# Queries and keys turned at 192 columns: two heads share a 32-row tile, and the query is written twice with the other head's rows zeroed

## Chip, cores and metric

The kernel runs on one core of a Trainium2 chip. The metric is the device time of one execution in microseconds (us), lower is better. TensorE is called PE, VectorE DVE, ScalarE ACT, GpSimd POOL and the queue engine SP, as the profile does.

## What is computed

One block of a small language model: 16 sequences of 128 tokens, width 192. Five embeddings and two time encodings are added and normalised, then comes attention with 12 heads of 16 columns, where each head's query and key are divided by their own root mean square, and then a mixture of 16 experts, of which each token takes one, with at most 64 tokens of a sequence for an expert. All of it is in float32. The part that the change touches:

```python
qkv = x @ qkv_w.T + qkv_b
qkv = qkv.reshape(B, N, 3, H, D).transpose(2, 0, 3, 1, 4)      # H = 12, D = 16
q, k, v = (qkv[0], qkv[1], qkv[2])
q = rms_norm(q, q_norm_w)
k = rms_norm(k, k_norm_w)
w = jnp.einsum('bhnd,bhmd->bhnm', q, k) * scale
w = jax.nn.softmax(w, axis=-1)
out = jnp.einsum('bhnm,bhmd->bhnd', w, v)
out = out.transpose(0, 2, 1, 3).reshape(B, N, C)
return out @ proj_w.T + proj_b
```

## The kernel before

The 16 sequences go through in 8 pairs (`NPAIR`); `u` is 0 or 1, the sequence within the pair. Each engine runs a function per turn (`pe_turn`, `act_turn`, `dve_turn`, `pool_turn`), 12 turns in all, written out by hand: in turn `t` the embedding of pair `t`, the projections of pair `t-1`, the scores of pair `t-2` and the output of pair `t-3` are in work. The order in these functions is the order in which the engine works, and semaphores hold the engines together. Turns 3 to 9 hold the bulk of the attention. After the last turn the tokens are sorted into lists by expert, and 20 tiles of 128 tokens go through the experts, until 342.4 us.

Within a pair the query and key take this way. PE multiplies (`qk`, lines 1332 and 1333) into `psum_q[u]`. ACT squares (`squared`, L632), DVE sums the squares (`sqr`, L974), takes the root of 48 columns in eight small steps (`hn`) and multiplies (`mu`, L1002). `mu` writes `qk_pad[u]`: 24 heads of 32 columns, the upper 16 of each being zeros that `blanks` wrote at the start (L891). PE turns them by float32 transposes against the identity, 96 columns (three heads) at a time: `tk` (L1365) four for the key, `tq` (L1373) four for the query. ACT copies the turned key (`kT_in`, L644, 96x512) and the turned query with the norm weights as a scale for each row (`qT_in`, L651, 96x512). So each head has its own 32 rows by 128 columns in `kT` and `qT`.

Then come two passes over the scores. `gs` (L1389) multiplies the 12 heads, each on one of three groups of 32 rows of PE, into the three banks of `psum_s`; DVE takes the largest score of each row and head (`gd`, L1010, a reduction of 1536 columns); PE turns the result (`tg`, L1395), ACT copies it negated (`guard_in`, L656), and PE multiplies again the other way round (`sT`, L1403) and subtracts the maximum by twelve small multiplications (`sub`, L1412). ACT takes the exponential (`exp_scores`, L661), and PE multiplies by the values (`at`, L1428). `psum_s` is shared by the two sequences: `gs` of one waits for the exponential of the other.

The order around the change: on PE, `tq(t-1, 0)`, `tk(t-1, 0)`, `tp(t-2, 1)` (L1436), `to(t-2, 0)` (L1326, L1327), `gs(t-1, 0)`, `tk(t-1, 1)`, `tq(t-1, 1)` stand at the end of a turn; the next begins with `to(·, 1)`, the two `pr` (the output projection, L1332 and L1333 with 192 columns), `tg(·, 0)`, `sT(·, 0)`, `sub(·, 0)`, then `tx` (L1342) and `tn` (L1326), then `gs(·, 1)`. On ACT, `values` (L638), `pv_in(·, 1)` (L670), `qT_in(·, 0)`, `kT_in(·, 0)` end a turn; the next has `oT_in(·, 0)` (L675), `kT_in(·, 1)`, `oT_in(·, 1)`, `guard_in(·, 0)`, `qT_in(·, 1)`, `xn_in` (L604), `exp_scores(·, 0)`. `xn_in` writes the normalised rows of the next pair, which `tx` turns. On DVE, `rs` (L1029) adds the output projection to the residual, and `sc3` (L1054) stands ahead of the second `gd`. In some turns PE also runs `keep` (L1469), matmuls whose result nobody reads. In its turn 8 DVE runs `place(0)` (L1121), which ranks the first eight sequences; PE is then at the end of its turn 7, and its `at(·, 1)` waits for that. Below, turns are counted by PE: turn `t` is the one that holds `gs(t-2, 1)`.

Of the kernel before, what the change touches and what calls it, by code (L numbers as in the profile page):

```python
# [70 lines left out]
def tower_kernel(nc, t, out):  # L71
    assert NBLK == 80 and NTILE == 20
    ctx = ExitStack()
    with ctx:
        def sb(name, shape, dt=F32):
            return ctx.enter_context(nc.sbuf_tensor(name, shape, dt))
# [32 lines left out]
        arena(8 * D)  # L109
        qk_pad = [arena(2 * HEADS * HPAD) for _ in range(2)]  # L110
        arena(WCOL - 4 * HEADS * HPAD)
        turned = arena(4 * CHUNKS * P)
        kT, qT = ([turned[:, (2 * k + u) * CHUNKS * P:(2 * k + u + 1) * CHUNKS * P] for u in range(2)] for k in range(2))
        terms_0 = turned[:, 0:8 * D].rearrange("p (k u d) -> p k u d", k=4, u=2)
# [55 lines left out]
        wrapped = shared[:, 2 * D + 5 * NSEQ:2 * D + 10 * NSEQ].rearrange("p (k n) -> p k n", k=5)  # L170
        qk_norm = sb("qk_norm", [GW, 2])
        qk_scale = sb("qk_scale", [GW, 1])
        mhalf = sb("mhalf", [P, 2, 2])
# [425 lines left out]
        def _(act):  # L599
# [41 lines left out]
            def kT_in(i, u):  # L641
                act.wait_ge(sem(f"p_kT{u}"), i + 1)
                freed(act, sem(f"p_sT{u}"), i)
                S.copy(kT[u][0:GW, :], (psum_t, psum_q[1])[u][0:GW, :]).then_inc(sem(f"kT{u}"), 1)  # L644

            def qT_in(i, u):
                act.wait_ge(sem(f"p_qT{u}"), i + 1)
                freed(act, sem(f"p_sT{u}"), i)
                if i == 0:
                    act.wait_ge(sem("qk_scale"), 1)  # L650
                S.activation(qT[u][0:GW, :], (psum_q[0], psum_t)[u][0:GW, :], ACT.Copy, scale=qk_scale[0:GW, 0:1]).then_inc(sem(f"qT{u}"), 1)  # L651

# [163 lines left out]
        def _(dve):  # L816
# [72 lines left out]
            def blanks():  # L889
                for u in range(2):  # L890
                    V.memset(qk_pad[u], 0.0).then_inc(sem("ones"), 1)  # L891
                for u in range(2):
                    V.memset(guard16[u][:, :], 0.0).then_inc(sem("ones"), 1)
                for u in range(2):
                    V.memset(squares[u][:, :, HD:HD + 1], RMS_EPS * HD).then_inc(sem("ones"), 1)
# [26 lines left out]
            def scale_in():  # L922
                dve.wait_ge(sem("const"), 16 * N_CONST)
                V.scalar_tensor_tensor(qk_scale[:, :], qk_norm[:, 0:1], HD ** 0.5 / ROOT_GAIN ** 2, qk_norm[:, 1:2], ALU.mult, ALU.mult).then_inc(sem("qk_scale"), 1)

# [71 lines left out]
            def mu(i, u):  # L997
                dve.wait_ge(sem("root"), 8 * i + 8)
                dve.wait_ge(sem(f"sq{u}"), i + 1)
                freed(dve, sem(f"p_kT{u}"), i)  # L1000
                freed(dve, sem(f"p_qT{u}"), i)
                V.tensor_tensor(qk_pad[u].rearrange("p (h d) -> p h d", d=HPAD)[:, :, 0:HD],  # L1002
                                psum_q[u][:, 0:2 * D].rearrange("p (h d) -> p h d", d=HD),
                                rs_qk[:, u, :].unsqueeze(2).broadcast_to([P, 2 * HEADS, HD]), ALU.mult).then_inc(sem(f"qk{u}"), 1)
# [219 lines left out]
            fraction(6)  # L1224
            dve.wait_ge(sem("ones"), 11)
            turns(dve_turn)
# [94 lines left out]
        def _(pe):  # L1321
# [38 lines left out]
            def tk(i, u):  # L1360
                pe.wait_ge(sem(f"qk{u}"), i + 1)
                if u == 0:
                    pe.wait_ge(sem("v"), i + 1)
                for c in range(CHUNKS):
                    last = T.transpose((psum_t, psum_q[1])[u][0:GW, c * P:(c + 1) * P], k_pad(u)[:, c * GW:(c + 1) * GW], ident[:, :])  # L1365
                last.then_inc(sem(f"p_kT{u}"), 1)

            def tq(i, u):
                pe.wait_ge(sem(f"qk{u}"), i + 1)
                if u == 1:  # L1370
                    pe.wait_ge(sem("kT0"), i + 1)
                for c in range(CHUNKS):
                    last = T.transpose((psum_q[0], psum_t)[u][0:GW, c * P:(c + 1) * P], qk_pad[u][:, c * GW:(c + 1) * GW], ident[:, :])  # L1373
                last.then_inc(sem(f"p_qT{u}"), 1)

            def gs(i, u):

                pe.wait_ge(sem(f"kT{u}"), i + 1)
                pe.wait_ge(sem(f"qT{u}"), i + 1)
                if i == 0:  # L1380
                    pe.wait_ge(sem("linear"), NPAIR - 1)
                if u == 0:
                    freed(pe, sem("probs1"), i)
                else:
                    pe.wait_ge(sem("probs0"), i + 1)
                for h in range(HEADS):
                    c, g = divmod(h, GROUPS)
                    rows_ = slice(g * HPAD, (g + 1) * HPAD)
                    last = T.matmul(psum_s[:, g, c * P:(c + 1) * P], qT[u][rows_, c * P:(c + 1) * P],  # L1389
                                    kT[u][rows_, c * P:(c + 1) * P], start=True, stop=True)  # L1390
                last.then_inc(sem(f"p_guard{u}"), 1)
# [5 lines left out]
            def sT(i, u):  # L1397

                pe.wait_ge(sem(f"guard{u}"), i + 1)
                for h in range(HEADS):  # L1400
                    c, g = divmod(h, GROUPS)
                    rows_ = slice(g * HPAD, (g + 1) * HPAD)
                    T.matmul(psum_s[:, g, c * P:(c + 1) * P], kT[u][rows_, c * P:(c + 1) * P],  # L1403
                             qT[u][rows_, c * P:(c + 1) * P], start=c == 0, stop=False)
# [11 lines left out]
            def at(i, u):  # L1416
# [262 lines left out]
```

## Time and profile before

| | us |
|---|---|
| three runs | 343.57, 344.88, 345.27 |
| median | 344.88 |
| the profiled execution | 344.49 |
| its span, first to last instruction | 342.4 |
| from the first `gs` to the last `gs` | 45.2 to 186.3 |

| engine | busy us | share of the span |
|---|---|---|
| PE matmul | 298.7 | 87% |
| DVE | 251.9 | 74% |
| POOL | 190.7 | 56% |
| ACT | 185.3 | 54% |

The busy shares are means over three stages (embedding, attention, experts) with limits of their own. What the change is worth has to be read from the turns of the attention, where no engine is idle for long and work passes between PE, ACT and DVE several times a turn. A row of the timeline gives start and duration; instructions of one engine overlap, so the step from one start to the next is shorter than the duration.

### The profile page before, as it was taken

What the parts mean: (1) busy time and instruction counts of PE and PEld (TensorE: products, weight loads), DVE (VectorE), ACT (ScalarE), POOL (GpSimd) and SP (SyncE); (2) the same over time, 40 slices, a digit from 0 to 9 for tenths busy, and PEclk for the clock granted to TensorE, in tenths of its full rate; (3) what the DMA queues carried; (4) which work ended last, traced back from release to release, by engine and by line L of the source; (5) the groups of instructions that cost most, each with busy time, mean ns of one, the idle gap of its engine ahead of it and who ended that gap; (6) DMA issues with size and microseconds to landing.
All of it is one profiled execution on the core that took longest, in us unless ns stands there. A gap on an engine that the chain in (4) does not pass through costs nothing.

```text
span 342.4 us, 9905 instructions
## 1 busy us (share of the span) xinstructions
PE 298.7 (87%) x3785; PEld 194.4 (57%) x3785; DVE 251.9 (74%) x733; ACT 185.3 (54%) x320; POOL 190.7 (56%) x179
## 2 busy tenths in 40 slices
PE   8975999999999999997999851799999999999960
PEld 3422566878687777766777530344555556555540
DVE  7757798789889898799867768400368988989930
ACT  2614384565666656564665420033767777778730
POOL 5778668878868773120361073725437667676321
PEclk9565699999999999999999995699999999999996
DMA  3434963426759682822929875111211212212100
GB/s 95 106 99 102 300 164 48 62 35 145 157 121 269 137 207 41 253 79 82 266 76 244 237 206 145 46 48 39 60 31 49 62 44 60 71 44 58 49 18 0
DMA packets 35647, 37.26 MB, mean 109 GB/s; under 512 B 5790, under 2 KB 33529, under 8 KB 35598
## 3 DMA queue, kind: packets, MB, share of 16 engines
q1 hardware_dynamic: 25680, 24.20, 25.0%
q0 software_dynamic: 9344, 11.84, 17.1%
q8 instruction: 30, 0.49, 0.6%
q10 hardware_dynamic: 576, 0.59, 0.5%
q14 instruction: 17, 0.14, 0.1%
HBM read 30.18 MB, written 6.82 MB: 108 GB/s over the span
## 4 chain that ended last, share of the span: by engine, by line
PE 52%; DVE 15%; issue 11%; ACT 7%; DVEq 5%; DMA 4%; POOL 3%; POOLq 0%; ACTq 0%
PE psum L1332 8%; PE psum L1333 7%; DVE shared L1282 7%; PE psum L1612 6%; PE psum L1389 5%; DVEq L1286 5%; PE psum L1588 5%; PE psum L1428 3%; PE psum L1469 3%; PE psum L1403 3%; PE psum L1593 2%; ACT shared L661 2%; POOL weights L413 2%; DMA weights<-pair_rows,ids 2%; PE psum L1600 2%
## 5 line engine op out<-in xcount | busy, mean ns | idle before, releaser
L1282 DVE COPY shared<-weights 128x1152 f32 x96 | 68.2, 766 | 18.7 <-issue 10.8
L575 POOL DMA_INDIRECT tower_out<-shared,oidx x20 | 25.2, 1260 | 39.3 <-DVE shared L1296 35.2
L787 ACT COPY shared<-weights 128x1152 f32 x32 | 36.8, 1153 | 0.3 <-issue 0.3
L1612 PE MATMUL psum<-shared 128*32 128x192 f32 x768 | 34.5, 328 | 2.4 <-DVE shared L1296 2.1
L1612 PEld LDWEIGHTS psum<-shared 128*32 128x32 f32 x768 | 24.7, 110 | 16.1 <-issue 12.1
L458 POOL TENSOR_TENSOR small<-small,mhalf 128x2 f32<-128x2 f32 x16 | 15.0, 935 | 30.0 <-DVE small L937 29.8
L1010 DVE TENSOR_REDUCE guard<-psum 128x12 bf16<-128x1536 f32 x16 | 28.1, 1758 | 2.0 <-PE psum L1389 1.8
L568 POOL DMA_INDIRECT shared<-token_rows,blk_token x20 | 21.7, 1085 | 9.4 <-issue 6.6
L485 POOL DMA_INDIRECT expert_lists<-tokens,slot_i x16 | 15.8, 988 | 18.4 <-DVE slot_i L1135 14.6
L762 ACT ACTIVATE shared<-psum 128x768 f32<-128x768 f32 x20 | 16.2, 812 | 18.1 <-PE psum L1593 18.1
L560 POOL DMA_INDIRECT blk_token<-expert_lists,blk_entry x20 | 20.9, 1046 | 8.4 <-issue 5.8
L1296 DVE SCALAR_TENSOR_TENSOR shared<-psum,shared 128x192 f32<-128x192 f32 x20 | 8.4, 418 | 23.1 <-PE psum L1612 21.4
L661 ACT ACTIVATE shared<-psum 128x1536 f32<-128x1536 f32 x16 | 23.1, 1445 | 2.4 <-PE psum L1412 2.2
L1588 PE MATMUL psum<-shared 128*32 128x384 f32 x256 | 24.0, 492 | 0.2 <-ACT shared L758 0.2
L1332 PE MATMUL psum<-shared 96*128 96x384 f32 (+1 forms) x64 | 24.0, 458 | 0.0
L758 ACT COPY shared<-psum 128x256 f32<-128x256 f32 x20 | 7.4, 372 | 27.6 <-PE psum L1570 27.6
L1333 PE MATMUL psum<-shared 97*128 97x384 f32 (+1 forms) x64 | 22.2, 429 | 0.0
L1389 PE MATMUL psum<-weights 32*128 32x128 f32 x384 | 18.7, 282 | 4.1 <-ACT weights L644 2.3
L1389 PEld LDWEIGHTS psum<-weights 32*128 32x128 f32 x384 | 15.8, 186 | 8.5 <-ACT weights L644 4.3
L766 ACT COPY shared<-psum 128x768 f32<-128x768 f32 x20 | 16.0, 802 | 7.5 <-PE psum L1600 7.5
L477 POOL TENSOR_TENSOR small<-small,mhalf 128x4 f32<-128x4 f32 x8 | 10.0, 1248 | 17.9 <-DVE small L1049 17.9
L1469 PE MATMUL psum<-shared 128*128 128x512 bf16 x69 | 19.2, 414 | 0.0
(215 smaller groups left out, 730.5 us busy)
## 6 DMA issues: line engine op xcount, KB each, us to landing
weights<-in_wo SPq DMA_DIRECT2D x16, 576.0 KB, 7.3
weights<-in_wi SPq DMA_DIRECT2D x32, 192.0 KB, 4.9
weights<-in_wi SPq DMA_DIRECT2D x32, 96.0 KB, 5.4
token_rows<-shared SPq DMA_DIRECT2D x14, 192.5 KB
tower_out<-shared SPq DMA_DIRECT2D x14, 96.0 KB
token_rows<-shared ACTq DMA_DIRECT2D x2, 192.5 KB, 5.7
blk_token<-expert_lists,blk_entry POOLq DMA_INDIRECT x20, 2.4
shared<-token_rows,blk_token POOLq DMA_INDIRECT x20, 3.2
```

The source lines that it names most:

```text
L568: G.indirect_dma_start(out=grow[q % 4], out_offset=None, in_=rows, in_offset=bass.IndirectOffsetOnAxis(ap=blk_token[:, q:q + 1], axis=0),) ...
L575: G.indirect_dma_start(out=out, out_offset=bass.IndirectOffsetOnAxis(ap=oidx[q % 2][:, :], axis=0), in_=res[q % 2], in_offset=None, bounds ...
L661: S.activation(probsT[u], psum_s.rearrange("p b c -> p (b c)"), ACT.Exp).then_inc(sem(f"probs{u}"), 1)
L787: S.copy(w_now[NB - 1][:, lo:hi], weights[:, bass.ds(last_at[q % 2] + lo, hi - lo)]).then_inc(sem(("wi_last", "wo_last")[part]), 1)
L1010: V.tensor_reduce(guard16[u][:, :].rearrange("p (g c) -> p g c", c=HPAD)[:, :, 0:CHUNKS], psum_s.rearrange("p g (c m) -> p g c m", m=P), A ...
L1282: V.tensor_copy(w_now[k][:, lo:hi], weights[:, bass.ds(at[q % 3][k] + lo, hi - lo)]).then_inc(sem(("wi_now", "wo_now")[part]), 1)
L1332: T.matmul(dst, xt[0:HALF, 0:P], w[0:HALF, 0, start:start + width], start=True, stop=False)
L1333: return T.matmul(dst, xt[0:k1, P:2 * P], w[0:k1, 1, start:start + width], start=False, stop=True)
L1389: last = T.matmul(psum_s[:, g, c * P:(c + 1) * P], qT[u][rows_, c * P:(c + 1) * P], kT[u][rows_, c * P:(c + 1) * P], start=True, stop=True)
L1469: T.matmul(bank, warm16[:, 0:P], warm16[:, :], start=True, stop=True)
L1588: T.matmul(hid_ps[k * BT:(k + 1) * BT, b, :], gT[:, b * P + k * BT:b * P + (k + 1) * BT], w[k][:, b * WI2:(b + 1) * WI2], start=True, stop ...
L1612: last = T.matmul(psum[q % 2][k * BT:(k + 1) * BT, 3, 0:D], hidT[:, c * P + k * BT:c * P + (k + 1) * BT], w[k][:, WI_COLS + c * D:WI_COLS ...
```

## The change

The zero columns go. `mu` writes the 384 columns of query and key as they are. A transpose of 96 columns now turns six heads instead of three, so `tk` and `tq` have two transposes each (`KCUTS` = 2), and a tile of 32 rows holds an even head in rows 0 to 15 and an odd head in rows 16 to 31. `kT` holds both heads' keys, 256 columns instead of 512. The query is written twice from the same PSUM columns, by two activations with two columns of `qk_scale`: one is zero in the odd heads' rows, the other in the even heads'. So a product over 32 rows has one head's terms and zeros. `gs` and `sT` have 12 multiplications as before, on the same places of `psum_s` in the same order of columns and row groups; what changes is which head stands there, and `at` picks its columns accordingly. The two memsets of 768 columns at the start go, and the waits on `qT` count two activations.

```diff
-        qk_pad = [arena(2 * HEADS * HPAD) for _ in range(2)]
+        qk_rows = [arena(2 * HEADS * HPAD)[:, 0:2 * D] for _ in range(2)]
...
-                S.copy(kT[u][0:GW, :], (psum_t, psum_q[1])[u][0:GW, :]).then_inc(sem(f"kT{u}"), 1)
+                S.copy(kT[u][0:GW, :], (psum_t, psum_q[1])[u][0:GW, 0:KCUTS * P]).then_inc(sem(f"kT{u}"), 1)
...
-                S.activation(qT[u][0:GW, :], (psum_q[0], psum_t)[u][0:GW, :], ACT.Copy, scale=qk_scale[0:GW, 0:1]).then_inc(sem(f"qT{u}"), 1)
+                for odd in range(2):
+                    S.activation(qT[u][0:GW, odd * KCUTS * P:(odd + 1) * KCUTS * P], (psum_q[0], psum_t)[u][0:GW, 0:KCUTS * P],
+                                 ACT.Copy, scale=qk_scale[0:GW, odd:odd + 1]).then_inc(sem(f"qT{u}"), 1)
...
-                for u in range(2):
-                    V.memset(qk_pad[u], 0.0).then_inc(sem("ones"), 1)
...
-                V.tensor_tensor(qk_pad[u].rearrange("p (h d) -> p h d", d=HPAD)[:, :, 0:HD],
+                V.tensor_tensor(qk_rows[u].rearrange("p (h d) -> p h d", d=HD),
...
-                for c in range(CHUNKS):
-                    last = T.transpose((psum_t, psum_q[1])[u][0:GW, c * P:(c + 1) * P], k_pad(u)[:, c * GW:(c + 1) * GW], ident[:, :])
+                for c in range(KCUTS):
+                    last = T.transpose((psum_t, psum_q[1])[u][0:GW, c * P:(c + 1) * P], qk_rows[u][:, D + c * GW:D + (c + 1) * GW], ident[:, :])
...
-                for c in range(CHUNKS):
-                    last = T.transpose((psum_q[0], psum_t)[u][0:GW, c * P:(c + 1) * P], qk_pad[u][:, c * GW:(c + 1) * GW], ident[:, :])
+                for c in range(KCUTS):
+                    last = T.transpose((psum_q[0], psum_t)[u][0:GW, c * P:(c + 1) * P], qk_rows[u][:, c * GW:(c + 1) * GW], ident[:, :])
...
-                for h in range(HEADS):
-                    c, g = divmod(h, GROUPS)
+                for h in by_tile:
+                    g, k, odd = tile_of(h)
+                    c = odd * KCUTS + k
                     rows_ = slice(g * HPAD, (g + 1) * HPAD)
                     last = T.matmul(psum_s[:, g, c * P:(c + 1) * P], qT[u][rows_, c * P:(c + 1) * P],
-                                    kT[u][rows_, c * P:(c + 1) * P], start=True, stop=True)
+                                    kT[u][rows_, k * P:(k + 1) * P], start=True, stop=True)
```

On PE, at the seam of two turns, the kernel before has these rows (L1373 is `tq`, L1365 `tk`, L1436 `tp`, L1326 and L1327 `to`, L1389 `gs`; xN is the number of instructions in a row):

```order
94 L1428 MATMUL psum<-shared,weights 32x128 x12
95 L1436 MATMUL psum<-ident,shared 128x128 x3
96 L1373 MATMUL psum<-ident,weights 96x128 x4
97 L1365 MATMUL psum<-ident,weights 96x128 x4
98 L1436 MATMUL psum<-ident,shared 128x128 x3
99 L1326 MATMUL psum<-ident,shared 96x128
100 L1327 MATMUL psum<-ident,shared 96x128
101 L1389 MATMUL psum<-weights 128x128 x12
102 L1365 MATMUL psum<-ident,weights 96x128 x4
103 L1373 MATMUL psum<-ident,weights 96x128 x4
104 L1326 MATMUL psum<-ident,shared 96x128
```

The changed kernel has these (L1378 is now `tq`, L1370 `tk`, L1444 `tp`, L1328 and L1329 `to`, L1395 `gs`):

```order
94 L1436 MATMUL psum<-shared,weights 32x128 x12
95 L1444 MATMUL psum<-ident,shared 128x128 x3
96 L1378 MATMUL psum<-ident,weights 96x128 x2
97 L1370 MATMUL psum<-ident,weights 96x128 x2
98 L1444 MATMUL psum<-ident,shared 128x128 x3
99 L1328 MATMUL psum<-ident,shared 96x128
100 L1329 MATMUL psum<-ident,shared 96x128
101 L1395 MATMUL psum<-weights 128x128 x12
102 L1370 MATMUL psum<-ident,weights 96x128 x2
103 L1378 MATMUL psum<-ident,weights 96x128 x2
104 L1328 MATMUL psum<-ident,shared 96x128
```

Nothing moves on PE: four rows lose half of their transposes, eight transposes a turn.

On ACT, over the same seam, the kernel before has (L638 `values`, L670 `pv_in`, L651 `qT_in`, L644 `kT_in`, L675 `oT_in`, L656 `guard_in`, L604 `xn_in`, L661 `exp_scores`):

```order
55 L638 COPY weights<-psum 128x24x16
56 L670 COPY shared<-psum 128x384
57 L651 ACTIVATE weights<-psum,qk_scale 96x512
58 L644 COPY weights<-psum 96x512
59 L675 COPY weights<-psum 96x256
60 L644 COPY weights<-psum 96x512
61 L675 COPY weights<-psum 96x256
62 L656 ACTIVATE guardT<-psum 96x128
63 L651 ACTIVATE weights<-psum,qk_scale 96x512
64 L604 ACTIVATE shared<-weights,small 128x192 x2
65 L661 ACTIVATE shared<-psum 128x1536
```

And the changed kernel (L654 `qT_in`, L646 `kT_in`, L679 `oT_in`, L660 `guard_in`, L606 `xn_in`, L665 `exp_scores`):

```order
57 L654 ACTIVATE weights<-psum,qk_scale 96x256 x2
58 L646 COPY weights<-psum 96x256
59 L679 COPY weights<-psum 96x256
60 L646 COPY weights<-psum 96x256
61 L679 COPY weights<-psum 96x256
62 L660 ACTIVATE guardT<-psum 96x128
63 L654 ACTIVATE weights<-psum,qk_scale 96x256 x2
64 L606 ACTIVATE shared<-weights,small 128x192 x2
65 L665 ACTIVATE shared<-psum 128x1536
```

Here too the order stands: each `qT_in` is two activations of 256 columns instead of one of 512, each `kT_in` half as wide.

## Rows read from the trace of the kernel before

**Rows 1.** Windows: stretch, busy time (instructions) of PE, PEld, DVE, ACT, POOL, granted clock, DMA.
```profile
30.00:38.00 8.00, 8.00 (x15) 3.89 (x14) 5.27 (x21) 2.22 (x4) 5.63 (x5) 0.50 0.88 226
107.87:126.42 18.55, 17.55 (x237) 14.17 (x237) 16.58 (x57) 11.93 (x27) 14.46 (x12) 1.00 0.86 201
146.04:167.17 21.13, 17.91 (x239) 14.36 (x239) 19.21 (x72) 11.91 (x27) 2.85 (x4) 1.00 0.41 115
```
**Rows 2.** Chain of waits, 99 to 121 us: start, duration, what.
```profile
100.81 1.17 PE psum L1389 x24
...
107.87 1.17 PE psum L1389 x24
...
119.34 1.17 PE psum L1389 x24
```
**Rows 3.** Timeline, ACT, turn 5: start, duration, instruction, idle before and releaser.
```profile
104.67 0.27 ACT L656 ACTIVATE guardT<-psum 96x128 bf16<-96x128 f32 x1 [1.07 <-PE psum L1395]
104.85 0.68 ACT L651 ACTIVATE weights<-psum,qk_scale 96x512 f32<-96x512 f32 x1
105.42 0.98 ACT L604 ACTIVATE shared<-weights,small 128x192 f32<-128x192 f32 x2
106.30 1.43 ACT L661 ACTIVATE shared<-psum 128x1536 f32<-128x1536 f32 x1
...
108.09 0.65 ACT L680 COPY weights<-psum 96x256 f32<-96x256 f32 x2
...
117.33 0.48 ACT L638 COPY weights<-psum 128x384 f32<-128x384 f32 x1 [1.37 <-PE psum L1428]
...
118.13 0.68 ACT L651 ACTIVATE weights<-psum,qk_scale 96x512 f32<-96x512 f32 x1
118.72 0.57 ACT L644 COPY weights<-psum 96x512 f32<-96x512 f32 x1
119.22 0.37 ACT L675 COPY weights<-psum 96x256 f32<-96x256 f32 x1
```
**Rows 4.** Timeline, PE, turn 5.
```profile
101.91 0.64 PE L1365 MATMUL psum<-ident,weights 128*96 128x128 f32 x4
102.38 0.60 PE L1373 MATMUL psum<-ident,weights 128*96 128x128 f32 x4
102.82 0.27 PE L1326 MATMUL psum<-ident,shared 128*96 128x128 f32 x1
...
104.42 0.22 PE L1395 MATMUL psum<-identb,guard 128*96 128x128 bf16 x1
...
105.56 0.40 PE L1412 MATMUL psum<-guardT,identb 4*128 4x128 bf16 x12
```
**Rows 5.** Timeline, DVE, turn 5.
```profile
102.21 1.76 DVE L1010 TENSOR_REDUCE guard<-psum 128x12 bf16<-128x1536 f32 x1
...
104.62 0.36 DVE L1029 TENSOR_TENSOR shared<-psum,weights 128x192 f32<-128x192 f32 x1 [0.31 <-PE psum L1333]
...
113.28 0.58 DVE L974 TENSOR_REDUCE ms_qk<-shared 128x24 f32<-128x408 f32 x1 [0.72 <-ACT shared L632]
```
**Rows 6.** Timeline, DVE, the start.
```profile
7.60 1.50 DVE L891 MEMSET weights<- 128x768 f32 x2
...
20.34 1.03 DVE L865 TENSOR_TENSOR weights<-weights 128x384 f32<-128x384 f32 x2 [4.46 <-DMA weights<-pair_rows,ids]
```
**Rows 7.** Timeline, PE, DVE and ACT, one row each of turns 3, 7 and 9.
```profile
68.52 1.04 PE L1469 MATMUL psum<-shared 128*128 128x512 bf16 x4
...
142.78 0.36 DVE L1029 TENSOR_TENSOR shared<-psum,weights 128x192 f32<-128x192 f32 x1 [0.36 <-PE psum L1333]
...
157.07 0.86 PE L1428 MATMUL psum<-shared,weights 128*32 128x128 f32 x24 [1.77 <-DVE shared L1121]
...
183.83 1.45 ACT L661 ACTIVATE shared<-psum 128x1536 f32<-128x1536 f32 x1 [0.48 <-PE psum L1412]
...
186.64 1.76 DVE L1010 TENSOR_REDUCE guard<-psum 128x12 bf16<-128x1536 f32 x1 [0.33 <-PE psum L1389]
```

More of the change, by code:

```diff
@@ L29 @@
 CHUNKS = HEADS // GROUPS
+KCUTS = CHUNKS // 2
 HPAD = 32
@@ L109, in tower_kernel @@
         arena(8 * D)
-        qk_pad = [arena(2 * HEADS * HPAD) for _ in range(2)]
+        qk_rows = [arena(2 * HEADS * HPAD)[:, 0:2 * D] for _ in range(2)]
         arena(WCOL - 4 * HEADS * HPAD)
         turned = arena(4 * CHUNKS * P)
-        kT, qT = ([turned[:, (2 * k + u) * CHUNKS * P:(2 * k + u + 1) * CHUNKS * P] for u in range(2)] for k in range(2))
+        qT = [turned[:, u * CHUNKS * P:(u + 1) * CHUNKS * P] for u in range(2)]
+        kT = [turned[:, (2 * CHUNKS + u * KCUTS) * P:(2 * CHUNKS + (u + 1) * KCUTS) * P] for u in range(2)]
         terms_0 = turned[:, 0:8 * D].rearrange("p (k u d) -> p k u d", k=4, u=2)
@@ L170, in tower_kernel @@
         wrapped = shared[:, 2 * D + 5 * NSEQ:2 * D + 10 * NSEQ].rearrange("p (k n) -> p k n", k=5)
-        qk_norm = sb("qk_norm", [GW, 2])
-        qk_scale = sb("qk_scale", [GW, 1])
+        qk_norm = sb("qk_norm", [GW, 3])
+        qk_scale = sb("qk_scale", [GW, 2])
         mhalf = sb("mhalf", [P, 2, 2])
@@ L923, in scale_in @@
                 dve.wait_ge(sem("const"), 16 * N_CONST)
-                V.scalar_tensor_tensor(qk_scale[:, :], qk_norm[:, 0:1], HD ** 0.5 / ROOT_GAIN ** 2, qk_norm[:, 1:2], ALU.mult, ALU.mult).then_inc(sem("qk_scale"), 1)
+                V.scalar_tensor_tensor(qk_scale[:, :], qk_norm[:, 0:2], HD ** 0.5 / ROOT_GAIN ** 2, qk_norm[:, 2:3].broadcast_to([GW, 2]), ALU.mult, ALU.mult).then_inc(sem("qk_scale"), 1)
             def variance(i, src, stats_at, mv_at, tag):
@@ L1224, in _ @@
             fraction(6)
-            dve.wait_ge(sem("ones"), 11)
+            dve.wait_ge(sem("ones"), 9)
             turns(dve_turn)
@@ L1333, in over_d, with tile_of @@
                 return T.matmul(dst, xt[0:k1, P:2 * P], w[0:k1, 1, start:start + width], start=False, stop=True)
-            def k_pad(u):
-                return qk_pad[u][:, HEADS * HPAD:]
+            by_tile = [2 * GROUPS * k + 2 * g + odd for odd in range(2) for k in range(KCUTS) for g in range(GROUPS)]
+            def tile_of(h):
+                return h % (2 * GROUPS) // 2, h // (2 * GROUPS), h % 2
             def tx(i):
                 pe.wait_ge(sem("xn"), 2 * i + 2)
-                freed(pe, sem("qT1"), i)
+                freed(pe, sem("qT1"), 2 * i)
                 for u in range(2):
@@ L1378, in gs @@
                 pe.wait_ge(sem(f"kT{u}"), i + 1)
-                pe.wait_ge(sem(f"qT{u}"), i + 1)
+                pe.wait_ge(sem(f"qT{u}"), 2 * i + 2)
                 if i == 0:
@@ L1399, in sT @@
                 pe.wait_ge(sem(f"guard{u}"), i + 1)
-                for h in range(HEADS):
-                    c, g = divmod(h, GROUPS)
+                for h in by_tile:
+                    g, k, odd = tile_of(h)
+                    c = odd * KCUTS + k
                     rows_ = slice(g * HPAD, (g + 1) * HPAD)
-                    T.matmul(psum_s[:, g, c * P:(c + 1) * P], kT[u][rows_, c * P:(c + 1) * P],
+                    T.matmul(psum_s[:, g, c * P:(c + 1) * P], kT[u][rows_, k * P:(k + 1) * P],
                              qT[u][rows_, c * P:(c + 1) * P], start=c == 0, stop=False)
@@ L1426, in at @@
                     c, g = divmod(h, P // HPAD)
-                    cut = (h % GROUPS * CHUNKS + h // GROUPS) * P
+                    tile, k, odd = tile_of(h)
+                    cut = (tile * CHUNKS + odd * KCUTS + k) * P
                     last = T.matmul(psum_m[u][g * HPAD:(g + 1) * HPAD, c * P:(c + 1) * P], v_aug[u][:, h * HPAD:(h + 1) * HPAD],
@@ L1638 @@
     ids = [a["x"], a["itok_BS_0_9999"], a["itok_BS_0_2047"], a["itok_BS_0_15"], a["itok_BS_0_3"]]
-    qk_norm = np.zeros((GROUPS, HPAD, 2), a["L0_attn_q_norm_w"].dtype)
-    qk_norm[:, :HD, 0] = a["L0_attn_q_norm_w"]
-    qk_norm[:, :HD, 1] = a["L0_attn_k_norm_w"]
+    qk_norm = np.zeros((GROUPS, 2, HD, 3), a["L0_attn_q_norm_w"].dtype)
+    qk_norm[:, 0, :, 0] = a["L0_attn_q_norm_w"]
+    qk_norm[:, 1, :, 1] = a["L0_attn_q_norm_w"]
+    qk_norm[:, :, :, 2] = a["L0_attn_k_norm_w"]
     time_w = np.zeros((4, 2 * D + 1), a[tok + "age_w"].dtype)
@@ L1664 @@
         "proj_wT": np.concatenate([a["L0_attn_proj_w"].T, a["L0_attn_proj_b"][None]]),
-        "qk_norm": qk_norm.reshape(GW, 2),
+        "qk_norm": qk_norm.reshape(GW, 3),
         "w_router": a["L0_ffn_w_router"],
```

## The prediction

> **What bounds the kernel now.** I read the busy time by stretch first, then the chain of waits of one middle turn, then the timelines of ACT, PE and DVE over it. The windows show that in a turn of 18.55 us PE is busy 17.55, DVE 16.58 and ACT 11.93, with the clock granted in full [rows 1]. No engine is full, so the turn must be a loop of hand-overs. The chain closes it: the first `gs` begins at 100.81, the second at 107.87, the next first one at 119.34 [rows 2]. The two legs have different ends.
>
> The long leg (107.87 to 119.34) is PE back to back from the second `gs` to `at(·, 1)`, until ACT, idle for 1.37 us, can start `values` at 117.33; then ACT in a row: `values`, `pv_in`, `qT_in` at 118.13, `kT_in` at 118.72 for 0.57, and `gs` starts when `kT_in` ends [rows 2, 3]. The transposes of `tq` and `tk` lie beside `values` and `pv_in` on ACT and end nothing.
>
> The short leg (100.81 to 107.87) is PE from `gs` through `tk`, `tq`, `to`, `pr` to `tg` at 104.42 (the last step of the leg's PE part); ACT waits for that 1.07 us, and then runs in a row `guard_in` 104.67, `qT_in` 104.85, `xn_in` 105.42, `exp_scores` 106.30, whose end starts the second `gs` [rows 2 to 4]. PE has its last `sub` out by 105.96 (105.56 + 0.40), so the exponential is held by ACT's own queue, not by the scores [rows 3, 4].
>
> DVE is not the bound but near: its first reduction ends at 103.97 (102.21 + 1.76), with no idle ahead of it, and it then waits 0.31 us for `pr` and 0.72 us for ACT's squares, some 1.0 us a turn [rows 5].
>
> **The change, part by part.** *Transposes.* Eight a turn go, four on the short leg. `tk` and `tq` of four take 0.47 and 0.44 from start to start (101.91, 102.38, 102.82), 0.91 in all; half of eight transposes is 0.45 us [rows 4]. I take 0.44, since the first of a group starts a little slower than the rest. `tg` can follow: `guard` is ready at 103.97 and PE would be there at 104.42 - 0.44 = 103.98, so nearly nothing of it is lost to DVE [rows 4, 5]. What PE saves at the end of the turn is covered by `values` and `pv_in` and counts zero.
>
> *The key's copy.* The trace has copies of both widths from PSUM: 0.57 for 96x512 and 0.37 for 96x256 [rows 3]. So each `kT_in` saves 0.20 us. One is on the long leg, just ahead of `gs`; the other is done while ACT waits for `tg` anyway.
>
> *The query's copies.* No row shows a scaled activation of 256 columns. From the rows of the two widths, 256 columns are worth 0.20, so one of 0.68 becomes 0.48. ACT overlaps neighbours: 0.68 long, but the next starts 0.57 or 0.59 later (104.85 to 105.42, 118.13 to 118.72), some 0.10 earlier [rows 3]. Two halves then step 0.38 each, 0.76 against 0.58, so `qT_in` costs **0.18 us more**. The bounds: zero more if a half steps 0.29, which is what two plain copies of 96x256 do (0.65 for both, less 0.37, is 0.28); 0.58 more if a half were as dear as the whole [rows 3]. I take 0.18 because the copies show a fixed part that a split pays twice. Both `qT_in` lie on the loop, one in each leg.
>
> The Trainium skill speaks against this split: "ScalarE: Activation LUTs", section "What ACT_TABLE_LOAD costs", has a fixed part for every ACTIVATE, a further one for each operand read by pointer, time by the column, and an overlap between neighbours. An estimate from that page's figures (186 + 93 + 0.833 for each column, less 93 of overlap, in ns) is 0.80 us for two halves against 0.61 for the whole, 0.19 more; rows and page agree on this within 0.01.
>
> *The rest.* `mu` writes the same 384 columns, now adjacent; the products of `gs` and `sT` are as many, as wide, and in the same order of places: zero. The two memsets are 1.50 us of DVE at 7.60, but DVE then waits 4.46 us for gathered rows until 20.34: that wait covers them, and if it were gone they would be worth up to 1.5 [rows 6]. The third column of the norm weights and the wider `scale_in` are nothing.
>
> **The sum.** In a middle turn the first `gs` moves by +0.18 - 0.20 = -0.02, and the exponential by -0.02 - 0.44 + 0.18 = **-0.28 us**. The second `gs` follows it. Turns 4 to 8 are such: 5 x 0.28 = 1.40. (Turn 7's `keep` only lengthens PE's part.)
> In turn 3 PE itself has no gap between `gs` and `gs`, because `keep` fills them [rows 7], so ACT's 0.18 is covered and the turn gains 0.02 + 0.44 = 0.46. Turn 9 has no `xn_in`, and there the exponential waits for PE's `sub`, not for ACT (0.48 us) [rows 7]: 0.46 again.
> At the end of turn 7 PE waits 1.77 us for DVE's `place`. DVE's chain up to there starts with the `rs` at 142.78, which had waited for `pr` [rows 7]; it gains the full 0.46 of PE's side, so 0.18 more than the 0.28 counted.
> In turn 2 the reduction on DVE is as late as the first `gs`, and `keep` stands before the second: I count 0.08, an estimate.
> Sum: 0.08 + 0.46 + 1.40 + 0.18 + 0.46 = 2.58 us. After the last `gs` there are no query or key turns; DVE waits 0.33 us for that `gs` [rows 7], and all that follows shifts whole. The profiled execution took 344.49 (span 342.4 and 2.1 around it): 344.49 - 2.58 = 341.9. It lay 0.4 under the median of the three runs, 344.88, from which the sum gives 342.3. I forecast between them, **342.1 us**, 0.8% faster.
>
> **The rivals.** *ACT gives it back* (slower). If a half costs e more in pairs than the whole, a middle turn moves by 2e - 0.64: 0.18 gives -0.28, **0.32 gives nothing, and above it the kernel is slower**. Turns 3 and 9 keep their 0.44 and pay e - 0.20 on the long leg. At the bound e = 0.58: middle turns +0.52 x 5, turns 3 and 9 -0.06 each, together +2.5: 347. For it: no row shows this shape, and ACT's queue does end both legs. Against it: the 0.57 and 0.37 of the copies, and 0.65 for two [rows 3]. At e between 0.26 and 0.36 the time is 343.5 to 345, no change.
>
> *Cheaper halves* (more gain). At e = 0 a middle turn would gain 0.64, but DVE's reduction then holds `tg` to about 0.45 to 0.6 in all; some 4.3 us over the turns: 340.2.
>
> *DVE takes over.* `tg` would come within 0.01 of the end of the reduction [rows 4, 5]. If DVE's chain does not move up with PE's, the 0.44 of each turn is lost into a wait for `guard`, and only turns 3 and 9 gain: about 343.7, no change. Against it: DVE's chain hangs on the squares of ACT, which hang on PE's `qk` behind the second `gs`, and it has 1.0 us to spare [rows 5].
>
> *The clock falls* (slower). PE loses 0.9 us of work a turn. At half clock the trace has a stretch of 8 us [rows 1]; one such stretch inside the turns would cost half its length, +4: 345.9. It decides if one fall comes in any turn. Against it: the clock stayed at 1.00 through the turn in which PE waited 1.77 us in one piece [rows 1, 7], and the new gaps are some tenths.
>
> *The transposes are covered* (it doesn't do what it says): if `tk` and `tq` were hidden behind DVE in all turns, nothing is left but -0.02 and +0.18: that is the no-change case of the two rivals above.
>
> **Numbers.** A measurement of this kernel tells about 0.5% (1.7 us) from no change. Forecast (340.9 to 343.1) 0.68; cheaper halves 0.06; no change, from either rival, 0.17; ACT gives it back or the clock falls 0.09. So faster 0.74, same 0.17, slower 0.09. The range 340.6 to 344.3 leaves out most of the cheapest halves, the upper end of no change and the slower cases, under 2 in 10.
>
> **What would show it.** Right: in the trace after, two rows of 96x256 of 0.48 us in `qT_in`, 0.38 apart; `kT_in` 0.37; `tk` and `tq` of two in 0.22 to 0.25; ACT still idle ahead of `guard_in` and not ahead of the exponential; turns of 18.27 us; the granted clock 1.00. Wrong: PE waiting for the reduction ahead of `tg` (DVE took over); halves of 0.55 us or more; a turn with a clock under 1.00; turns of 18.5 us with a new idle ahead of the exponential.

## The result, and the profile after

The kernel with the change takes **340.49 us** (median of 11 runs, 338.89 to 342.06), the kernel before 344.09 beside it (11 runs, 341.52 to 346.01): a ratio of 0.9889, 95% interval 0.9864 to 0.9914, so 1.1% faster. The forecast was 342.1 us with a range of 340.6 to 344.3: the sign held and so did most of the mechanism, the gain was 3.6 us where 2.6 had been summed, and the time lies 0.1 under the range. The same kernel run again (below) gave 0.9925 [0.9901, 0.9950]. A ratio leaves out runs in a slower state, over 1.5% above the fastest of their kernel: here only the two slowest of experiment 7.

The profiled execution took 338.89 us. Its page:

```profile
span 337.0 us, 9784 instructions
...
PE 292.3 (87%) x3714; PEld 187.2 (56%) x3721; DVE 250.4 (74%) x731; ACT 184.1 (55%) x336; POOL 192.2 (57%) x179
```

The windows of turns 6 and 8, as in [rows 1] (stretch, busy time of PE, PEld, DVE, ACT and POOL, granted clock, DMA):

```profile
106.08:124.23 18.15, 16.88 (x228) 13.34 (x229) 16.27 (x56) 11.70 (x29) 14.31 (x12) 1.00 0.87 204
143.44:164.11 20.67, 17.30 (x230) 13.46 (x231) 19.12 (x71) 11.70 (x29) 2.84 (x4) 1.00 0.46 120
```

Turn 6, a middle one, fell from 18.55 to 18.15 us and turn 8 from 21.13 to 20.67, both at the full clock. PE lost 0.67 us of busy time in turn 6, and 0.40 of it came off the turn. ACT, with two instructions more (29 against 27), is busy 0.23 less. The chain of waits over the same turn, which answers to [rows 2]:

```profile
106.08 1.17 PE psum L1395 x24
...
116.30 0.33 ACT weights L654
...
117.14 0.27 ACT weights L646
...
117.45 1.17 PE psum L1395 x24
118.62 0.35 PE psum L1370 x2
118.98 0.22 PE psum L1378 x2
...
122.65 1.45 ACT shared L665
...
124.23 1.17 PE psum L1395 x24
```

It is the same loop with the same ends. The long leg (second `gs` to the next first one) is 117.45 - 106.08 = 11.37 where it was 11.47, the short leg 124.23 - 117.45 = 6.78 where it was 7.08. ACT, which answers to [rows 3], on the short leg of turn 5 and the end of the long leg of turn 6:

```profile
102.73 0.27 ACT L660 ACTIVATE guardT<-psum 96x128 bf16<-96x128 f32 x1 [1.38 <-PE psum L1401]
102.90 0.82 ACT L654 ACTIVATE weights<-psum,qk_scale 96x256 f32<-96x256 f32 x2
103.62 0.98 ACT L606 ACTIVATE shared<-weights,small 128x192 f32<-128x192 f32 x2
104.49 1.44 ACT L665 ACTIVATE shared<-psum 128x1536 f32<-128x1536 f32 x1
...
115.93 0.48 ACT L674 COPY shared<-psum 128x384 f32<-128x384 f32 x1
116.30 0.84 ACT L654 ACTIVATE weights<-psum,qk_scale 96x256 f32<-96x256 f32 x2
117.03 0.38 ACT L646 COPY weights<-psum 96x256 f32<-96x256 f32 x1
```

The pair of `qT_in` steps 0.72 (102.90 to 103.62) and 0.73 (116.30 to 117.03) where one activation stepped 0.57 and 0.59: **the split costs 0.14 to 0.15 us, not 0.18**. `kT_in` is 0.38 for 0.57. The exponential has no idle time ahead of it and is still held by ACT's own queue. PE and DVE, which answer to [rows 4] and [rows 5]:

```profile
102.44 0.26 PE L1401 MATMUL psum<-identb,guard 128*96 128x128 bf16 x1
...
115.73 0.38 PE L1378 MATMUL psum<-ident,weights 128*96 128x128 f32 x2
...
120.63 0.22 PE L1401 MATMUL psum<-identb,guard 128*96 128x128 bf16 x1
```

```profile
20.39 1.03 DVE L869 TENSOR_TENSOR weights<-weights 128x384 f32<-128x384 f32 x2 [1.55 <-DMA weights<-pair_rows,ids]
...
96.83 0.75 DVE L1084 SCALAR_TENSOR_TENSOR shared<-shared 128x192 f32<-128x192 f32 x2 [0.31 <-DVE shared L1077]
...
100.62 1.76 DVE L1012 TENSOR_REDUCE guard<-psum 128x12 bf16<-128x1536 f32 x1
...
118.75 1.76 DVE L1012 TENSOR_REDUCE guard<-psum 128x12 bf16<-128x1536 f32 x1
```

In turn 6 the reduction ends at 120.51 (118.75 + 1.76) and `tg` starts at 120.63, so DVE does not hold PE there, but the margin is 0.12 us where it was 0.45 [rows 4, 5]. In turn 5 it is 0.06 (102.38 to 102.44), and there DVE does hold `tg`. The first DVE row is as late as in [rows 6] (20.39 against 20.34), without the memsets. The second is an idle time of 0.31 us in turn 5 that the kernel before doesn't have.

**Where the time went, turn by turn.** Second `gs` to second `gs`, from the two timelines of PE:

| turn | before | after | difference | forecast |
|---|---|---|---|---|
| 3 | 18.58 | 18.03 | -0.55 | -0.46 |
| 4 | 18.54 | 18.13 | -0.41 | -0.28 |
| 5 | 18.54 | 18.47 | -0.07 | -0.28 |
| 6 | 18.55 | 18.15 | -0.40 | -0.28 |
| 7 | 19.62 | 19.21 | -0.41 | -0.28 |
| 8 | 21.13 | 20.67 | -0.46 | -0.46 |
| 9 | 18.26 | 17.71 | -0.55 | -0.46 |
| sum | 133.22 | 130.37 | -2.85 | -2.50 |

The idle time of 0.31 us in turn 5 is in every trace of the changed kernel, so -2.85 is what the turns gave; without it the sum would be near -3.16. The spans differ by more, 342.4 against 337.0. The second `gs` of turn 2 is 0.76 us earlier (51.45 against 52.21), and from the last `gs` to the end it is 155.18 where it was 156.97. Neither can be put down to the change: over all traces of this study that `gs` begins between 50.71 and 52.21 us in kernels with the padded tiles and between 51.45 and 52.92 in those without, and the tail takes 154.95 to 156.97 us with them and 154.51 to 156.63 without. The tail begins with a group that ran at either level of the clock, from one execution to the next; here the one of after, at the full one (before it took 2.79 us, from 220.66):

```profile
216.58 1.50 PE L1596 MATMUL psum<-weights,shared 128*32 128x384 f32 x16 [0.54 <-ACT shared L762]
```

So single spans can't be compared to a microsecond here; the turns can, to some hundredths, and the medians with their intervals.

### The profile page after: what moved, and what is told of

The parts are those of the page before. It is cut to its first block, busy times and chain, and to the rows that moved or that the text cites. A ratio compares the mean times of both kernels' runs of the same rounds, so it can differ in the third digit from the quotient of the medians.

```text
span 337.0 us, 9784 instructions
## 1 busy us (share of the span) xinstructions
PE 292.3 (87%) x3714; PEld 187.2 (56%) x3721; DVE 250.4 (74%) x731; ACT 184.1 (55%) x336; POOL 192.2 (57%) x179
## 4 chain that ended last, share of the span: by engine, by line
PE 40%; DVE 21%; issue 12%; DMA 8%; ACT 7%; DVEq 6%; POOL 4%; POOLq 0%; ACTq 0%
PE psum L1334 7%; DVE shared L1284 7%; PE psum L1335 6%; PE psum L1395 5%; DVEq L1288 5%; PE psum L1620 3%; DMA blk_token<-expert_lists,blk_entry 3%; PE psum L1596 3%; PE psum L1436 3%; PE psum L1410 3%; ACT shared L665 2%; DMA shared<-token_rows,blk_token 2%; PE psum L1477 2%; POOL weights L415 2%; ACT weights L654 2%
## 5 line engine op out<-in xcount | busy, mean ns | idle before, releaser
L570 POOL DMA_INDIRECT shared<-token_rows,blk_token x20 | 22.7, 1134 | 9.7 <-issue 6.9
L665 ACT ACTIVATE shared<-psum 128x1536 f32<-128x1536 f32 x16 | 23.1, 1446 | 2.3 <-PE psum L1419 2.0
L1395 PE MATMUL psum<-weights 32*128 32x128 f32 x384 | 18.7, 282 | 3.8 <-ACT weights L646 2.1
L1395 PEld LDWEIGHTS psum<-weights 32*128 32x128 f32 x384 | 15.8, 186 | 8.1 <-issue 4.2
L1482 PE MATMUL psum<-time_w,weights 4*128 4x385 f32 x32 | 19.9, 802 | 0.0
L1410 PE MATMUL psum<-weights 32*128 32x128 f32 x384 | 18.7, 283 | 0.0
```

The source lines that it names most:

```text
L570: G.indirect_dma_start(out=grow[q % 4], out_offset=None, in_=rows, in_offset=bass.IndirectOffsetOnAxis(ap=blk_token[:, q:q + 1], axis=0),) ...
L665: S.activation(probsT[u], psum_s.rearrange("p b c -> p (b c)"), ACT.Exp).then_inc(sem(f"probs{u}"), 1)
L1410: T.matmul(psum_s[:, g, c * P:(c + 1) * P], kT[u][rows_, k * P:(k + 1) * P], qT[u][rows_, c * P:(c + 1) * P], start=c == 0, stop=False)
```

## The experiments

Turns are counted as before: turn t holds the second `gs` of `t - 2`. "Padded" is the kernel before.

**1. The same kernel again**, without an edit.

> The changed kernel once more, for a second trace of it. The loop theory: the way from the first product of a pair to the last (gs of pair 0 to gs of pair 7) is 3.2 us shorter than in the kernel before, turns of the middle 18.1 to 18.2 us, and the rest of the gain of 3.6 us is where the clock rises in the first 45 us. The rival (the start gives a steady part): the first gs lies 0.5 us or more ahead of 45.2 even where the clock rises as late as in the kernel before. Time 340.5, ratio 0.989.

Median 340.77 us (9 runs), ratio 0.9925 [0.9901, 0.9950]. The second interval is a gain of 1.7 to 3.4 us, and the 2.85 us of the turns lie in it; the first is 3.0 to 4.7 us, and they lie 0.1 below it. Turns 3 to 7 repeat to 0.02 (18.02, 18.13, 18.46, 18.13, 19.21), but turn 8 took 21.60. Windows of that turn, and of 5 us in it:

```profile
144.28:165.88 21.60, 18.51 (x231) 14.78 (x231) 19.24 (x71) 11.90 (x29) 2.85 (x4) 0.92 0.43 115
154.00:159.00 5.00, 3.72 (x39) 3.03 (x39) 3.91 (x16) 1.95 (x5) 0.00 (x0) 0.69 0.36 119
```

The granted clock fell inside this turn. Is that the change's doing? The next run asks.

**2. The kernel before again**, without an edit.

> The kernel before once more, for a second trace. Where the clock stays at 1.00 its turns are those of the first trace (18.58, 18.47, 18.54, 18.55, 19.62, 21.13, 18.26 us between second gs and second gs), within 0.05. If the spell of half clock behind PE's wait for place in turn 7, seen in four of five traces of changed kernels, comes from the change, it is not here; if it comes in the kernel before too, the change has no part in it. No theory of mine tells which beforehand; I give 0.5 to each.

343.20 us, and its turn 8 took 22.39 where [rows 1] have 21.13, with a clock under 1.00 from about 157 to 161 us; its other turns are as before to 0.01. So the fall comes with the padded kernel too, and costs 0.9 and 1.3 us in these two traces. Whether the change makes it more frequent isn't shown: over all traces without the filling of experiment 8 it stands in four of the seven without the padded tiles and in one of the four with them.

**3. The end-of-turn and the short-leg transposes apart.** Two further transposes of the same columns come back in `tk` and in `tq`, for one tile only, beside the new copies:

```diff
+                if u == 1:
+                    for c in range(KCUTS):
+                        last = T.transpose((psum_t, psum_q[1])[u][0:GW, (KCUTS + c) * P:(KCUTS + c + 1) * P], qk_rows[u][:, D + c * GW:D + (c + 1) * GW], ident[:, :])
```

(and the same in `tq` with the query's columns). For `u == 1`, the short leg:

> The changed kernel with two more transposes in tk and in tq of the second sequence (between gs and tg). Loop theory: each middle turn is 0.44 longer, 18.55 to 18.6 instead of 18.13, all of it in the short leg (6.78 becomes 7.22). Rival, DVE's reduction holds tg now, so part of the PE work is covered: under 0.35.

342.26 us. Its chain of waits in turn 6:

```profile
108.12 1.17 PE psum L1401 x24
...
119.48 1.17 PE psum L1401 x24
...
126.69 1.17 PE psum L1401 x24
```

The long leg is 11.36, as with the change, the short leg 7.21 where the change has 6.78. Turns: 18.57, 18.64, 18.57 and 19.65 for 18.13, 18.47, 18.15 and 19.21 (turn 5, where the change's short leg waits for DVE, gets less), so **0.44 us a turn, all of it on the short leg**, as taken in the sum.

For `u == 0`, at the end of the turn:

> The changed kernel with two more transposes in tk and in tq of the first sequence (the end of the long leg). The prediction said that these are covered by values and pv_in on ACT, zero a turn. What I read from the traces since: ACT's first activation of the query then waits for tq by 0.06 us, so middle turns 18.19 to 18.21, the 0.06 in the long leg (11.36 becomes 11.42).

339.63 us. Its chain in turn 6:

```profile
106.97 1.17 PE psum L1401 x24
...
118.38 1.17 PE psum L1401 x24
...
125.15 0.90 PE psum L1401 x16
```

The long leg is 11.41 for 11.37, and the turns are 18.18, 18.48, 18.18 and 19.26: **0.03 to 0.05 more in turns 4, 6 and 7, 0.11 in turn 9**, where the forecast said none. Why turn 9 has more isn't shown. For the middle turns the reason stands in the kernel before, PE and ACT at the end of turn 6:

```profile
117.50 0.60 PE L1373 MATMUL psum<-ident,weights 128*96 128x128 f32 x4
...
117.70 0.48 ACT L670 COPY shared<-psum 128x384 f32<-128x384 f32 x1
```

`tq` ends at 118.10 and `qT_in` starts at 118.13 [rows 3], 0.43 after `pv_in` at 117.70. With two transposes `tq` ends at 116.11 (115.73 + 0.38), and `qT_in` starts at 116.30, 0.37 after `pv_in` at 115.93. So the padded `qT_in` had waited those 0.06 us for PE.

**4. The copies alone**, on the padded kernel: all sixteen transposes stay, the copies have the new sizes.

```diff
-                S.copy(kT[u][0:GW, :], (psum_t, psum_q[1])[u][0:GW, :]).then_inc(sem(f"kT{u}"), 1)
+                S.copy(kT[u][0:GW, 0:2 * P], (psum_t, psum_q[1])[u][0:GW, 0:2 * P]).then_inc(sem(f"kT{u}"), 1)
...
-                S.activation(qT[u][0:GW, :], (psum_q[0], psum_t)[u][0:GW, :], ACT.Copy, scale=qk_scale[0:GW, 0:1]).then_inc(sem(f"qT{u}"), 1)
+                for k in range(2):
+                    S.activation(qT[u][0:GW, 2 * k * P:2 * (k + 1) * P], (psum_q[0], psum_t)[u][0:GW, 2 * k * P:2 * (k + 1) * P],
+                                 ACT.Copy, scale=qk_scale[0:GW, 0:1]).then_inc(sem(f"qT{u}"), 1)
```

> The kernel before, all transposes kept, but with the key's copy of 256 columns instead of 512 and the query's as two activations of 256; half of the key tile is not written, so the scores of half the heads are not the reference's. Loop theory: long leg -0.19 + 0.15 = -0.04, short leg +0.15, so middle turns 18.65 instead of 18.54 (0.11 slower). Rival, the copies are where the gain is: faster than 18.5.

341.81 us, in an execution with a high clock at the start, so the turns decide: 18.62 (turn 4), 18.62 (6) and 19.70 (7), **0.07 to 0.08 more than before**, the long leg 0.07 shorter (11.40) and the short leg 0.15 longer (7.21). ACT in turn 6:

```profile
116.53 0.48 ACT L672 COPY shared<-psum 128x384 f32<-128x384 f32 x1
116.96 0.83 ACT L652 ACTIVATE weights<-psum,qk_scale 96x256 f32<-96x256 f32 x2
117.69 0.36 ACT L644 COPY weights<-psum 96x256 f32<-96x256 f32 x1
```

The pair steps 0.73 here too. (Half of the key tile isn't written, so this kernel serves for its times alone.) Without the transposes' gain the new copies would have made the kernel slightly slower: the change lives on PE's shorter short leg. The parts make up the whole: -0.44 (short leg) - 0.05 (end of turn) + 0.08 (copies) = -0.41, which is what a middle turn lost.

**5. One activation instead of two**, which reads the 256 columns twice and writes 512:

```diff
-                for odd in range(2):
-                    S.activation(qT[u][0:GW, odd * KCUTS * P:(odd + 1) * KCUTS * P], (psum_q[0], psum_t)[u][0:GW, 0:KCUTS * P],
-                                 ACT.Copy, scale=qk_scale[0:GW, odd:odd + 1]).then_inc(sem(f"qT{u}"), 1)
+                S.activation(qT[u][0:GW, :].rearrange("p (o c) -> p o c", o=2),
+                             (psum_q[0], psum_t)[u][0:GW, 0:KCUTS * P].unsqueeze(1).broadcast_to([GW, 2, KCUTS * P]),
+                             ACT.Copy, scale=qk_scale[0:GW, 0:1]).then_inc(sem(f"qT{u}"), 1)
```

> The changed kernel with the query copied by one activation of 512 columns, which reads the 256 turned columns twice with one scale; so both halves hold the same head's query, and the odd heads' scores are not the reference's. It takes away the price of the split, 0.15 us in each leg of a turn. Loop theory with ACT as the end of both legs: 0.29 a turn, some 2 us less than the changed kernel (338.5, ratio 0.983). Rival, DVE's reduction is by now the end of the short leg up to tg: what the long leg gains is lost there, only 0.15 a turn, 1 us less (339.5, ratio 0.986), and PE shows idle time ahead of tg.

Median 340.81 us (9 runs), ratio 0.9915 [0.9887, 0.9943], not told from the change. In the trace the long leg is 11.21 to 11.23 in turns 4, 6, 7 and 9 for 11.35 to 11.37: 0.12 to 0.16, the price of the split once more. On the short leg the same saving mostly doesn't come through (6.75 and 6.91 in turns 4 and 6, for 6.78 in both), while in turn 7, where `tg` comes 1.04 us behind the reduction, it does (7.72 for 7.85). PE's timeline in turn 6, and behind it, from the chain of waits, the reduction that it waits for:

```profile
120.76 0.49 PE L1335 MATMUL psum<-shared,weights 97*128 97x192 f32 x2
121.34 0.26 PE L1401 MATMUL psum<-identb,guard 128*96 128x128 bf16 x1
```

```profile
119.53 1.77 DVE guard L1012
121.30 0.04 issue
```

`tg` starts 0.04 us after the reduction's end (119.53 + 1.77): now DVE holds it. Turn 6 is 18.12, against 18.15 with the change, and turn 4 17.98 against 18.13. **The rival "DVE takes over" decides at about the turn that the change has reached**: outside turn 5 nothing of the change's gain was lost to it, but in turns 4 to 6 half or more of a further saving on ACT is. Over the six turns without turn 8, where the clock fell in this trace, it comes to 0.8 us less than the change, nearer to the rival's 1 us than to the 2 us expected of ACT alone.

**6. The memsets back**, with full tiles of 768 columns again and the wait on `ones` at 11:

```diff
+                for u in range(2):
+                    V.memset(qk_full[u], 0.0).then_inc(sem("ones"), 1)
```

> The changed kernel with the two memsets of 768 columns on DVE put back at the start. If the wait of DVE for the gathered rows covers them, as the prediction said: the same time as the changed kernel (340.5, ratio 0.989), and the first large addition (word rows of pair 0) still at 20.4 us. If they were on the way to the first turn: 0.5 to 1.5 us more, ratio 0.991 to 0.993.

Median 339.74 us (6 runs), ratio 0.9885 [0.9852, 0.9918]: the memsets cost nothing that the medians can tell, as forecast. Their 1.5 us are back on DVE, and the first row of the words still begins at 20.43. In one point this trace differs: turn 5 takes 18.19 us, not 18.47 or 18.46 as in the two traces of the change, and the 0.31 us of idle time are gone. So leaving the memsets out costs some 0.28 us in turn 5, which is less than the medians can tell.

**7. The query ahead of the guard** on ACT, in the changed and in the padded kernel:

```diff
-                    guard_in(t - 2, 0)
                     qT_in(t - 2, 1)
+                    guard_in(t - 2, 0)
```

> The changed kernel with the second query copy (two activations) moved ahead of the guard copy on ACT, into the 1.3 us in which ACT waits for tg. ACT then goes from the guard copy to xn_in and the exponential. Loop theory: the exponential comes 0.40 us earlier, until PE's sub holds it; turns 4 to 8 of 17.75 us, 2.0 us less in all than the changed kernel: 338.5, ratio 0.983. Rival, DVE has no slack left: turns stay within 0.1 of 18.15, DVE shows no idle ahead of the sum of squares, time 340.5.

> The kernel before, only the query copy moved ahead of the guard copy on ACT. From its trace PE's sub ends at 105.96, 0.34 ahead of the exponential; so middle turns 18.54 - 0.30 = 18.25, of the same size as the change itself brings (18.13), and turns 3 and 9 as before.

ACT on the short leg of turn 4, in the changed kernel with this edit:

```profile
83.84 0.83 ACT L654 ACTIVATE weights<-psum,qk_scale 96x256 f32<-96x256 f32 x2
85.01 0.27 ACT L660 ACTIVATE guardT<-psum 96x128 bf16<-96x128 f32 x1 [0.33 <-PE psum L1401]
85.18 0.97 ACT L606 ACTIVATE shared<-weights,small 128x192 f32<-128x192 f32 x2
86.33 1.45 ACT L665 ACTIVATE shared<-psum 128x1536 f32<-128x1536 f32 x1 [0.18 <-PE psum L1419]
```

`qT_in` now fills the wait for `tg`, the exponential waits for PE's `sub` instead of ACT, and the turn is 17.70 instead of 18.13, the short leg 6.35 instead of 6.78. On the padded kernel the same reorder gives 0.28 (18.26 instead of 18.54; 343.17 us). Yet the median is 341.77 us (6 runs, 338.60 to 345.99), and the ratio without the two slowest 0.9899 [0.9843, 0.9956], not told from the change. Part of it shows in the trace, where turn 5 took 19.67 us with this row in it:

```profile
90.84 1.49 PE L1335 MATMUL psum<-shared 97*128 97x384 f32 x2
```

In turn 4 the same group took 0.81 us: the granted clock was 0.62 from 90 to 92 us and 0.53 from 92 to 94. Whether such a fall also made the two slowest runs (344.27 and 345.99 us) isn't shown, since they left no trace; their mean granted clocks, 0.916 and 0.911, were the lowest of the six.

**8. Against the fall of the clock**: multiplications without use ahead of the second `at`, where PE waits 1.74 us for DVE's `place` at the end of turn 7, alone and with edit 7 (there also one more `keep` ahead of the second `gs`):

```diff
+                if t == 7:
+                    pe.wait_ge(sem("probs1"), t - 1)
+                    keep(psum_s[:, 0, :], 7)
```

> The changed kernel with seven matmuls nobody reads in the 1.74 us in which PE waits for DVE's ranks at the end of turn 7 (7 x 0.22 = 1.5 us). If that wait is what lets the clock fall in turn 8 (five of nine traces so far, 1.0 to 1.3 us each time), the clock stays at 1.00 there and turn 8 is 20.7 us: on average 0.6 us less than the changed kernel, ratio 0.989 or a little below. If the keep matmuls run over into the wait's end, turn 8 is longer by up to 0.2. Rival: the spell depends on something else and stays.

> The changed kernel with the query copy ahead of the guard copy, the seven matmuls of kept_warm, and one such matmul in each wait for the exponential (0.43 us). From the trace of query_first: turns 4, 5 and 6 of 17.7 us, turn 7 18.8, no spell of half clock between 50 and 200 us. 3.1 us (the change) and 5 x 0.42 less than the kernel before, so 338.4 to 338.9, ratio 0.985. If the clock still falls inside the turns, single executions of 342 and more come back as they did in query_first, and the ratio is 0.990.

The first: median 339.09 us (6 runs, 338.57 to 343.09), ratio 0.9875 [0.9844, 0.9907]. The second: 339.74 us (6 runs), ratio 0.9894 [0.9859, 0.9930]. PE in the first:

```profile
154.00 1.67 PE L1477 MATMUL psum<-shared 128*128 128x512 bf16 x7
155.90 0.86 PE L1436 MATMUL psum<-shared,weights 128*32 128x128 f32 x24 [0.23 <-DVE shared L1123]
```

The gap is filled and turn 8 is 20.67 and 20.54, at the full clock in both. But in six of the eleven other traces it was at the full clock without the filling too, so two traces prove nothing, and neither median is told from that of the change; for the second a ratio of 0.985 had been expected. No version is shown to beat it.

## Why the prediction came out as it did

**The bound, the legs and their ends: right in the main.** ACT's queue still ends both legs, `tg` does not wait for the reduction outside turn 5, and the clock was at 1.00 through the turns of the profiled execution. The period of turn 6 came out at 18.15 us, not at the 18.27 that was named as the sign.

**The step that failed is the size of a middle turn, -0.28 where -0.40 to -0.41 was measured (turns 4, 6 and 7)**, in two of its terms. First, "what PE saves at the end of the turn is covered by `values` and `pv_in` and counts zero": it was 0.05 a turn (experiment 3). The chain named ACT alone there, but `tq` ended 0.03 us before `qT_in` began, so PE and ACT ended together. Second, **the price e of the split, 0.18, measured 0.14 to 0.15**, and it stands in a turn twice. With both, the long leg is 0.14 - 0.20 - 0.05 = -0.11 (forecast -0.02) and the short leg -0.44 + 0.15 = -0.29 (forecast -0.26), together -0.40.

An estimate from the Trainium skill ("ScalarE: Activation LUTs", "What ACT_TABLE_LOAD costs") had put the split at 0.19 more, by a fixed part per ACTIVATE less an overlap. The trace has 0.14 to 0.15; a half is 0.467 us in the median of its 32 instructions, where an estimate from the page's figures is 0.49:

```profile
L654 ACT ACTIVATE weights<-psum,qk_scale x32: 460/467/481, 42.8 to 179.4; 96x256 f32<-96x256 f32 x32
```

**Turns 3 and 9, and the extra 0.18 of turn 8.** Each of turns 3 and 9 gained 0.55 where 0.46 stood: the reasoning that the split's price is covered there held, and the difference is the same long leg (0.44 + 0.11). Turn 8's 0.46 agrees with 0.28 + 0.18 only in the number. The second `at`, which waits for `place`, moved by 0.43 against turn 6's second `gs` (from 157.07 - 126.42 = 30.65 to 154.45 - 124.23 = 30.22), as the forecast's 0.46 for it says; but 0.41 of that is turn 7's own gain, so 0.02 and not 0.18 was left as an extra. What filled its place is the stretch from there to the first `gs`, which lost 0.14 where 0.02 was summed, and a short leg that lost 0.30.

**Turn 2.** The 0.08 us can't be seen: that `gs` moves by 1.5 us between executions of either kind.

**Sum.** Turns 3 to 9 gave -2.85, where -2.50 was summed: the better middle turns and turns 3 and 9 brought more, and turn 5 lost most of its part to DVE's idle time. The forecast of 342.1 us lay 1.6 above the measured time. Of this 0.35 is in the turns. Some 0.6 is the starting point: the forecast started between 344.49 and 344.88 us, and the kernel before had medians of 344.09, 343.30 and 343.84 us in the result and two later series. The rest, about 0.7, lies outside these turns or in the scatter of the medians, and no trace places it; that part is chance as far as these runs show.

**The memsets** were counted zero, on the ground that DVE's wait for the gathered rows covers them. At the start this held (experiment 6). But without them DVE is idle for 0.31 us in turn 5, which costs some 0.28 us; the forecast had no term for this.

**The rivals.** *ACT gives it back* is refuted at this size: e is 0.14 to 0.15, far from the 0.32 at which a turn gains nothing. It is real as a mechanism: the copies alone cost 0.08 a turn. *Cheaper halves* was half true, in the direction and not in the size. *DVE takes over* happened in turn 5 alone and is next elsewhere (experiment 5). *The clock falls* happens in five of eleven traces at the wait for `place`, in the kernel before as well, though the forecast argued from one trace that this wait leaves the clock alone; whether the change has a part in how often isn't shown. *The transposes are covered* is refuted by 0.44 a turn on the short leg.

## What to carry to other kernels

Where two engines end a step within some hundredths of a microsecond of each other, the chain names one of them and hides the other: compare the end of the last instruction of each before counting a saving on one of them as zero. Price a split from the steps between starts of neighbours, not from durations, and let the range reach as far on the side of the terms counted zero as on that of the terms counted. And where single executions scatter by nearly as much as the edit is worth, the period of a loop in two traces measures it to some hundredths of a microsecond. Leaving out work that costs nothing where it stands can still move something later, as the memsets did: look at every turn, not at the sum alone.

## What the runs showed of the hardware

**The granted clock varies from execution to execution, with the same kernel.** Behind PE's wait of 1.74 to 1.77 us for `place` (2.04 with the query first) it fell to the lower level of 1.2 GHz in five of the eleven traces without the filling (padded and changed kernels alike) and stayed at 2.4 GHz in six. The turn took 0.8 to 1.3 us more where it fell. Two traces have such a fall elsewhere in the turns, with 0.43 us as PE's only wait of the leg in front of it (both with the query first, where PE waits so in every middle turn): 90 to 94 us (experiment 7) and 166 to 171 us (the padded kernel of experiment 7, whose turn 9 took 19.94 us). PE in the changed kernel's second trace, right behind that wait:

```profile
155.28 0.98 PE L1436 MATMUL psum<-shared,weights 128*32 128x128 f32 x24 [1.75 <-DVE shared L1123]
156.19 0.90 PE L1444 MATMUL psum<-ident,shared 128*128 128x128 f32 x3
```

In the first trace the second of these groups took 0.55 us behind a wait of 1.74. What in the execution decides it isn't shown. Over the first 30 us the mean granted clock was 1.00 in the profiled execution of after and 0.70 in that of before, which is not tied to the change: the second execution of the changed kernel had 0.71, and the padded kernel of experiment 7 had 1.00. None of the three traces with 1.00 there has the fall behind `place`, too few to conclude from.

**An idle time of 0.31 us on DVE between two of its own instructions** (ahead of L1084, in turn 5; 0.30 in one trace) stands in all eight traces without the two memsets, and in none of the five with them. What it waits for the profile doesn't say (it names the instruction before). The kernels of these eight traces differ on PE and ACT but have the same program on DVE, which speaks for a cause in DVE's own program rather than in a wait for another engine; that is argued, not shown, and the cause stays open. It cost turn 5 some 0.3 us in the changed kernel, where DVE holds `tg` by then, and more with the query first (18.41 against 17.70 in turns 4 and 6, in the second kernel of experiment 8).
